# Attention with a shift read from a table, squares of the absorbed weights on ScalarE, and the query projection copied by VectorE and rounded by ScalarE

### What does this kernel compute?

```python
x = hidden                                   # (2, 1024, 512)
h = layernorm(x)
q = ((h @ Wq_c.T + bq_c) @ Wq_up.T + bq_up)  # 192 latents -> 32 heads of 128 + 64
kv = h @ Wkv_c.T + bkv_c                     # 64 latents + 64 rope columns
k = concat(kv_nope @ Wk_up.T + bk, kv_rope)  # v likewise
scores = einsum('bhqd,bhkd->bhqk', q, k) / sqrt(192)
o = einsum('bhqk,bhkv->bhqv', softmax(scores), v)
x = x + einsum('bhsv,Hv->bsH', o, Wo) + bo
x = x + ffn(layernorm(x))                    # three sign matrices, two relus
```

### Which lines change?

In `attention`, the shift of each score tile is made by one VectorE operation from `c_lift` and the maximum, where there were two; `c_lift` now holds the constant alone. VectorE makes the float32 copy of the projected queries, behind ScalarE's rounding of them, and TensorE and GpSimd wait for that copy. In `prepare`, the two maxima over the absorbed weights on VectorE go; ScalarE squares the high parts with a running sum behind the split, squares the latent weights in place of their absolute values, and takes square roots ahead of the query scale.

```diff
@@ prepare, GpSimd
-            nc.gpsimd.memset(wmax[:], 0.0).then_inc(const, 1)
+            nc.gpsimd.memset(wsum[:], 0.0).then_inc(wsum_clear, 1)
+            nc.gpsimd.memset(f32(split[1][:, :, 0, :]), 0.0).then_inc(wsum_clear, 1)
+            nc.gpsimd.memset(f32(split[1][0:QB, :, 2, :]), 0.0).then_inc(wsum_clear, 1)
@@ prepare, ScalarE
+            def squares(g, i):
+                act.wait_ge(split_done, g + 2)
+                act.wait_ge(squared, 2 * g + 3)
+                nc.scalar.activation(junk[0][:], f32(split[i][:, :, 0, :]), ACT.Square,
+                                     accum_out=wsum[:, 0, ds(g + 1, 1)]).then_inc(squared, 1)
+                nc.scalar.activation(junk[1][0:QB], f32(split[i][0:QB, :, 2, :]), ACT.Square,
+                                     accum_out=wsum[0:QB, 1, ds(g + 1, 1)]).then_inc(squared, 1)
...
                     read_absorbed(n, 0)
+                    squares(2 * n - 1, 1)
                     read_turned(nxt, (2, 3))
                     read_absorbed(n, 1)
+                    squares(2 * n, 0)
...
+            act.wait_ge(q_step, 2)
+            nc.scalar.activation(root[:], rooted[:], ACT.Sqrt).then_inc(roots_out, 1)
@@ prepare, VectorE
+                dve.wait_ge(squared, 2 * g + 1)
                 high, low = split[i][:, :, 0, :], split[i][:, :, 1, :]
-                v.reduce_max(wmax[:, ds(g, 1), 0], full[:, :, 0, :], AX.XY, apply_absolute_value=True)
-                v.reduce_max(wmax[0:QB, ds(g, 1), 1], full[0:QB, :, 1, :], AX.XY, apply_absolute_value=True)
...
             turns(dve, head, turn)
+            reach_of_queries()
             scale_of_queries()
...
-            v.tensor_scalar(keep["c_lift"][:].rearrange("p (n h u) -> p n u h", n=NB, h=NH),
-                            psA[:].rearrange("p (n u h) -> p n u h", n=NB, h=NH), LIFT, None, ALU.add)
+            v.scalar_tensor_tensor(out=keep["c_lift"][:], in0=keep["c_all"][:], scalar=LIFT, in1=keep["c_all"][:],
+                                   op0=ALU.add, op1=ALU.subtract)
@@ attention, GpSimd: low_q
-                pool.wait_ge(q_high, nxt + 1)
+                pool.wait_ge(q_copied, nxt + 1)
@@ attention, TensorE: unit 1, ahead of pv_high
-                            pe.wait_ge(q_high, g + 2)
+                            pe.wait_ge(q_copied, g + 2)
@@ attention, ScalarE: high_q
-                nc.scalar.activation(qef[i][:], O[:], ACT.Identity, bias=bias, scale=factor)
                 nc.scalar.activation(qeH[i][:], O[:], ACT.Identity, bias=bias, scale=factor).then_inc(q_high, 1)
@@ attention, VectorE
+            def copy_q(nxt, h, i):
+                dve.wait_ge(q_filled, nxt + 1)
+                dve.wait_ge(q_high, nxt + 1)
+                v.tensor_scalar(qef[i][:], O[:], keep["qscale"][:, 0:1], keep["beff"][:, ds(h, 1)],
+                                ALU.mult, ALU.add).then_inc(q_copied, 1)
...
                 def negated(u):
-                    v.scalar_tensor_tensor(out=top[:, col:col + 1], in0=mx[:, col:col + 1], scalar=keep["unscale"][:, 0:1],
-                                           in1=bias, op0=ALU.mult, op1=ALU.add).then_inc(top_ready, 1)
-                    dve.wait_ge(top_ready, 4 * g + u + 1)
-                    v.tensor_tensor(shift[:, col:col + 1], lifted, top[:, col:col + 1], ALU.subtract).then_inc(shift_ready, 1)
+                    v.scalar_tensor_tensor(out=shift[:, col:col + 1], in0=mx[:, col:col + 1], scalar=keep["unscale"][:, 0:1],
+                                           in1=keep["c_lift"][:, at], op0=ALU.mult, op1=ALU.subtract,
+                                           reverse1=True).then_inc(shift_ready, 1)
...
                 for u in range(UN):
                     ...
+                    if u == 1 and on and exists(g + 1):
+                        copy_q(g + 1, h + 1 if not isinstance(g, int) else (h + 1) % NH, 1 - par)
```

More of the change, by code:

```diff
@@ L101, in prepare @@
         power, scale, kbias, kinv = (sb(n, [P, 1]) for n in ("kv_power", "kv_scale", "kv_bias", "kv_inverse"))
-        wmax, wtop, reach = sb("w_max", [P, NH // HG, 2]), sb("w_top", [P, 2]), sb("q_reach", [P, 2])
+        wsum, rooted, root, reach = (sb(n, s) for n, s in (("w_squares", [P, 2, 1 + NH // HG]), ("root_of", [P, 4]), ("roots", [P, 4]), ("q_reach", [P, 2])))
+        junk = [sb(f"squares{i}", [P, HG, P]) for i in range(2)]
         btop, term, top, qpower = (sb(n, [P, 1]) for n in ("beff_top", "term_bound", "term_top", "q_power"))
@@ L124, in prepare @@
             sem(n) for n in ("wabs_ready", "bound_done", "bound_out", "power_out", "scale_out", "k_scaled"))
-        qbound_done, q_step, reach_done, term_turned, top_spread = (
-            sem(n) for n in ("qbound_done", "q_step", "reach_done", "term_turned", "top_spread"))
+        qbound_done, q_step, reach_done, term_turned, top_spread, squared, wsum_clear, roots_out, c_ready = (
+            sem(n) for n in ("qbound_done", "q_step", "reach_done", "term_turned", "top_spread", "squared", "wsum_clear",
+                             "roots_out", "c_ready"))
         wc_high, wc_ready, bsum_done, bsum_out, cT_done, cT_out, c_done = (
@@ L157, in _ @@
             nc.gpsimd.memset(ones_all[:], 1.0).then_inc(const, 1)
-            nc.gpsimd.memset(wmax[:], 0.0).then_inc(const, 1)
-            pool.wait_ge(const, 6)
+            pool.sem_inc(squared, 1)
+            pool.wait_ge(const, 5)
             nc.gpsimd.affine_select(out=ident[:], in_=ident[:], compare_op=ALU.not_equal, fill=1.0, base=0,
@@ L270, in head @@
             def head(n):
-                pe.wait_ge(const, 7)
+                pe.wait_ge(const, 6)
                 turned(n, range(UN))
@@ L313, in _ @@
             pe.wait_ge(wc_ready, 1)
+            pe.wait_ge(q_step, 1)
             mm(psA[0:NH, 0:1], bqk[:], ones[:], start=True, stop=True).then_inc(bsum_done, 1)
@@ L364, in head @@
             def head(n):
-                act.wait_ge(const, 6)
+                act.wait_ge(const, 5)
                 deviation(n)
@@ L371, in head @@
                 read_turned(n, range(UN))
-                nc.scalar.activation(wabs[:, :, P:3 * P], wl[:, :, P:3 * P], ACT.Abs).then_inc(wabs_ready, 1)
+                nc.scalar.activation(wabs[:, :, P:3 * P], wl[:, :, P:3 * P], ACT.Square).then_inc(wabs_ready, 1)
+                act.wait_ge(wsum_clear, 3)
+            def squares(g, i):
[5 more added lines that the diff above has]
+                                     accum_out=wsum[0:QB, 1, ds(g + 1, 1)]).then_inc(squared, 1)
             def read_projected(n, which):
@@ L398, in turn @@
                     read_absorbed(n, 0)
+                    squares(2 * n - 1, 1)
                     read_projected(n, (1,))
                     read_absorbed(n, 1)
+                    squares(2 * n, 0)
                     read_projected(n, (2,))
+                    squares(2 * n + 1, 1)
             turns(act, head, turn)
@@ L484, in reach_of_queries @@
             def reach_of_queries():
[L486 to L492, removed]
+                dve.wait_ge(squared, 2 * groups + 3)
+                v.reduce_max(rooted[:, 2:4], wsum[:], AX.X).then_inc(q_step, 1)
+                dve.wait_ge(roots_out, 1)
+                v.scalar_tensor_tensor(out=bound[:, 1:3], in0=root[:, 0:2], scalar=NORM_MAX, in1=pbabs[:, 1:3],
+                                       op0=ALU.mult, op1=ALU.add).then_inc(scale_out, 1)
                 dve.wait_ge(scale_out, 3)
-                v.scalar_tensor_tensor(out=reach[:, 0:1], in0=wtop[:, 0:1], scalar=bound[:, 1:2], in1=reach[:, 1:2],
+                v.tensor_tensor(reach[:, 1:2], root[:, 3:4], bound[:, 2:3], ALU.mult).then_inc(scale_out, 1)
+                dve.wait_ge(scale_out, 4)
+                v.scalar_tensor_tensor(out=reach[:, 0:1], in0=root[:, 2:3], scalar=bound[:, 1:2], in1=reach[:, 1:2],
                                        op0=ALU.mult, op1=ALU.add).then_inc(q_step, 1)
@@ L538, in turn @@
                 if nxt is None:
-                    reach_of_queries()
+                    dve.wait_ge(qbound_done, 1)
+                    v.tensor_copy(rooted[:, 0:2], psT[0][:, 0:2]).then_inc(q_step, 1)
                     dve.wait_ge(emptied, groups + 1)
@@ L558, in _ @@
             v.tensor_copy(keep["c_all"][:].rearrange("p (n h u) -> p n u h", n=NB, h=NH),
-                          psA[:].rearrange("p (n u h) -> p n u h", n=NB, h=NH))
-            v.tensor_scalar(keep["c_lift"][:].rearrange("p (n h u) -> p n u h", n=NB, h=NH),
-                            psA[:].rearrange("p (n u h) -> p n u h", n=NB, h=NH), LIFT, None, ALU.add)
+                          psA[:].rearrange("p (n u h) -> p n u h", n=NB, h=NH)).then_inc(c_ready, 1)
+            dve.wait_ge(c_ready, 1)
+            v.scalar_tensor_tensor(out=keep["c_lift"][:], in0=keep["c_all"][:], scalar=LIFT, in1=keep["c_all"][:],
+                                   op0=ALU.add, op1=ALU.subtract)
 def event(g, k):
@@ L592, in attention @@
         recip_row = [sb(f"recip_row{i}", [P, BLK]) for i in range(2)]
```

(17 more changed lines are left out.)

### What did one profiled run look like?

How to read it: one execution, slowest core, us unless ns; L and a number is a source line. 1 busy time by engine, 2 the same in 40 slices (tenths; PEclk the granted TensorE clock), 3 DMA queues, 4 the chain that set the end, 5 groups by cost and what they waited for, 6 DMA issues and landing times. The chain is left out here.

```text
span 2116.9 us, 38219 instructions
## 1 busy us (share of the span) xinstructions
PE 1948.3 (92%) x11020; PEld 1208.0 (57%) x11020; DVE 1838.8 (87%) x3000; ACT 1511.3 (71%) x2616; POOL 1237.3 (58%) x1345
## 2 busy tenths in 40 slices
PE   7889999999988899999999999999888898989799
PEld 5645555555555555555555555655555555555477
DVE  6669999999899999999899999898899999998674
ACT  4367777777777777777777777777677777777544
POOL 3236666666665656666656666666665555656620
PEclk9899999999999999999999999999999999999899
DMA  5421111111111111111111111111111111111201
GB/s 184 157 76 30 39 40 40 40 30 40 41 32 39 30 40 40 30 40 40 41 30 40 40 34 36 40 40 40 31 30 40 30 33 37 31 39 26 77 20 60
DMA packets 74311, 95.21 MB, mean 45 GB/s; under 512 B 25857, under 2 KB 48417, under 8 KB 74273
## 3 DMA queue, kind: packets, MB, share of 16 engines
q1 hardware_dynamic: 70176, 86.33, 15.9%
q0 software_dynamic: 4096, 8.40, 1.3%
HBM read 83.95 MB, written 10.75 MB: 45 GB/s over the span
## 5 line engine op out<-in xcount | busy, mean ns | idle before, releaser
L866 ACT ACTIVATE PTH<-X 128x512 f16<-128x512 f32 x1024 | 555.8, 596 | 233.1 <-PE X L775 233.1
L918 DVE TENSOR_TENSOR PTL<-X,PTH 128x512 f16<-128x512 f32 x1024 | 657.7, 683 | 54.2 <-ACT PTH L866 52.1
L883 ACT ACTIVATE prob<-S,shift,unscale 128x1024 f32<-128x1024 f32 x512 | 620.2, 1211 | 97.3 <-DVE shift L938 96.2
L775 PE MATMUL X<-ident,prob 128*128 128x128 f32 x4096 | 548.9, 277 | 122.6 <-ACT prob L883 122.6
L927 DVE TENSOR_REDUCE mx<-S 128x1 f32<-128x1024 f32 x512 | 621.6, 1214 | 11.2 <-PE S L795 11.2
L775 PEld LDWEIGHTS X<-ident,prob 128*128 128x128 f32 x4096 | 456.4, 141 | 286.5 <-ACT prob L883 146.9
L793 PE MATMUL S<-kvTH,qeH 128*128 128x512 f16 x1024 | 391.8, 383 | 2.8 <-POOL qeL L702 2.8
L794 PE MATMUL S<-kvTL,qeH 128*128 128x512 f16 x1024 | 392.2, 383 | 0.0
L795 PE MATMUL S<-kvTH,qeL 128*128 128x512 f16 x1024 | 392.2, 383 | 0.0
L737 POOL TENSOR_TENSOR onormH<-osum,recip_row 128x512 fp32r<-128x512 f32 x128 | 196.2, 1533 | 277.6 <-ACT osum L892 277.6
L938 DVE TENSOR_TENSOR shift<-c_lift,top 128x1 f32<-128x1 f32 x512 | 252.7, 494 | 57.2
(11 more groups left out here) (232 smaller groups left out, 2194.7 us busy)
## 6 DMA issues: line engine op xcount, KB each, us to landing
recip_row<-row_scratch SPq DMA_DIRECT2D x128, 256.0 KB, 4.2
weff<-weff_scratch SPq DMA_DIRECT2D x128, 192.0 KB, 4.1
wv<-in_wv POOLq DMA_DIRECT2D x128, 64.0 KB, 4.0
raw<-in_raw SPq DMA_DIRECT2D x8, 772.0 KB, 5.0
weff_scratch<-w_split SPq DMA_DIRECT2D x8, 768.0 KB, 5.1
x<-in_x SPq DMA_DIRECT2D x4, 1024.0 KB, 6.8
x_all<-in_x SPq DMA_DIRECT2D x3, 1024.0 KB, 6.8
out<-y SPq DMA_DIRECT2D x3, 1024.0 KB, 4.2
```

What stands on the lines that cost most here:

```text
L775: last = nc.tensor.transpose(X[:, k % 2, j * P:(j + 1) * P], prob[unit][:, tile * P:(tile + 1) * P], ident[:])
L866: nc.scalar.activation(PTH[p][:, part:part + 4, unit * P:(unit + 1) * P], X[:, k % 2, :].rearrange("p (k c) -> p k c", k=4), ACT.Copy).the ...
L883: nc.scalar.activation(prob[u][:], S[:, u % 2, :], ACT.Exp, bias=shift[:, col:col + 1], scale=keep["unscale"][:, 0:1], accum_out=rs[:, col ...
L918: v.tensor_tensor(PTL[p][at], X[:, k % 2, :].rearrange("p (k c) -> p k c", k=4), PTH[p][at], ALU.subtract).then_inc(low_out, 1)
```

### How fast was the old version?

| | before |
|---|---|
| time, median of 3 (lowest to highest) | 2106.07 us (2104.74 to 2110.47) |
| the profiled execution's own time | 2118.55 us |
| its span | 2116.9 us |
| TensorE (PE) busy | 1948.3 us, 92% |
| VectorE (DVE) busy | 1838.8 us, 87% |
| ScalarE (ACT) busy | 1511.3 us, 71% |
| GpSimd (POOL) busy | 1237.3 us, 58% |
| granted clock of TensorE, mean | 0.984 |

### What happened to the run time?

New time over old: 0.9258, so faster.

The changed kernel takes 1951.64 us (median of 4, 1948.49 to 1951.72), the kernel before 2106.75 us (median of 4, 2104.74 to 2110.47): ratio 0.9258, 95% interval 0.9242 to 0.9274, 155 us faster. The prediction was 2003 us with a range of 1950 to 2065 us; the measured time lies 2 us inside the lower end.

The account below looks back on a forecast made before the run. VectorE was taken to set the pace late, then TensorE at 13.7 us a head after the change. 2106 us less 105 in attention (115 less 10), plus 2 in preparation, gave 2003 us, 8 in 10 between 1950 and 2065 us.

Parts of the forecast that it names:

- the sum: Whole kernel: 2106 us, less 105 us in attention, plus 2 us in the preparation, giving 2003 us.
- VectorE sets the pace late, by its busy time: Late attention: VectorE busy 278.01 of 300 us, 14.3 us a head; TensorE 266.29, 13.7 us a head.
- The removed operation is worth 494 ns and 0.11 us of gap, 2.4 us a head: Attention, between maximum and exponential: removing one tiny VectorE operation per tile, four a head, saves 2.4 us a head.
- The copy costs 0.7 us and falls where VectorE waits anyway: Attention: one 128x512 copy from PSUM per head, 0.7 us, while VectorE waits for ScalarE's pass over the previous tile.
- ScalarE is behind both, so the 775 ns that it loses add nothing to the gain: Attention: ScalarE trails VectorE and TensorE; it loses a 775 ns pass, for which no gain was counted.
- TensorE's 13.7 us a head is then the bound, so a head takes 13.8 us: Attention: with VectorE at about 12.6 us, TensorE bounds; heads go from 14.7 to about 13.8 us, 115 us over 128.
- The 10 us taken off for a remainder in the chain: Attention: 10 us deducted from the 115 us gain for waits in a head's chain that don't shrink.
- The preparation, 2 us less to 5 us more: Ahead of attention: two maxima per group leave VectorE, ScalarE gains two squares, plus a square root; 2 us counted.
- The strongest other way: the surviving operation takes over the delay and the copy holds up the low parts: Attention: little saved, copy delays low parts and TensorE by 0.3 us a head, 2145 us; chance of slower 0.07.

### Why the forecast had the right direction and two thirds of the gain

The main cause of the 155 us: one operation in place of two between a row's maximum and its exponential stopped VectorE from waiting for GpSimd, and the copy's move took a ScalarE pass out of the way of the next exponential. The copy's move needed the single operation; the single operation helped by itself. One operation with the copy left on ScalarE measured 2035.57 us, 71 us under the kernel before; two operations with the copy on VectorE 2224.63 us, slower than the kernel before; both changes 1951.64 us.

The direction was forecast for a cause that was only in part the real one, and the time, 51 us under the forecast, lies 2 us inside its range. Over half of the gain, the 84 us of the copy's move, came from a step that the forecast gave no gain, so that the sum came near is in part luck.

- **VectorE sets the pace late, by its busy time.** Half right. It was the engine in the way, but not by load. Its operations on one column lasted over 0.9 us 176 times of 1,024, each ending with an operation of GpSimd. With GpSimd's normalising operations cut to 32 of 512 columns, which leaves out the rest of a head's output, and nothing else changed, the kernel before took 2033.09 us. Conversely 101 us more of VectorE's time, off the path, left the changed kernel at 1953.18 us, 1.5 us more.
- **The removed operation is worth 494 ns and 0.11 us of gap, 2.4 us a head.** The size came out: VectorE's busy time, the new copy included, fell by 1.8 us a head (1838.8 to 1608.9 us over 128), where 1.7 was forecast. But the 494 ns were no duration of that operation: with short GpSimd operations it took 198 ns on average and 0.16 us most often, the rest was waiting. An average of 494 ns for one column should have been read as two populations.
- **The copy costs 0.7 us and falls where VectorE waits anyway.** It cost 810 ns, and that it delays nothing held, as long as the shift is one operation. With two, the kernel with this copy took 2224.63 us, 209 of its 1,024 operations on one column lasted 0.9 us or more where it had been 176, and with GpSimd's operations short the same kernel took 1969.97 us, so most of the loss was this waiting.
- **ScalarE is behind both, so the 775 ns that it loses add nothing to the gain.** This failed. By busy share, 71%, it is behind; but its two passes of 0.78 us held back the exponential behind them, and TensorE with it. With both passes on ScalarE and the one operation in place, heads stayed at 13.9 to 14.0 us; with one pass they were 13.2 to 13.3 us. That 0.7 us a head is 84 us of the time.
- **TensorE's 13.7 us a head is then the bound, so a head takes 13.8 us.** This is the mis-sized term of the sum. A head took 13.3 us on average, and in the late window, where TensorE is recorded busy for 300.00 of 300 us, 13.2 us. So 13.7 us a head, from recorded busy time with modelled ends, was too high for a bound; probably because each matmul before a wait keeps its modelled tail, which no run isolates. That TensorE is the bound even now isn't shown: its weight loads still wait 57.7 us for the exponential (146.9 us before), so 13.2 us is itself an upper bound on what it needs. From 14.56 us to 13.33 us is 1.23 us a head, 156 us, against the 0.9 us and 115 us of the sum, which started from 14.7 us. The 10 us taken off for a remainder in the chain were not there either.
- **The preparation, 2 us less to 5 us more.** Outside that, though small: it gained 6.1 us. With the old preparation put back the kernel took 1957.74 us.
- **The strongest other way: the surviving operation takes over the delay and the copy holds up the low parts.** Its delay did not pass on: 2 of 512 shifts last 0.9 us or more. But that was a matter of where it falls: in 122 of 128 heads a shift starts 1.3 to 1.5 us into a GpSimd operation of 1.54 us and has little left to wait for. Nor did the copy hold up TensorE, whose matmuls have no recorded idle time in the late window. A kernel slower than the 2145 us of this way does exist, with two operations and the copy on VectorE, but that isn't the one that was forecast.

The Trainium skill, in Perfetto Trace Analysis, section "Tensor Engine Instruction (MATMUL, LD_WEIGHTS)", says that the end of a matmul in the profile is estimated from the instruction's size and a delay of SBUF, not observed. That agrees with 13.7 us of busy time in heads that can run in 13.2.

The runs do not separate how much of the last 18 us (two operations with short GpSimd operations against one with long ones, 1969.97 and 1951.64 us) is the second operation and how much the other timing of GpSimd. Two is also the only number of operations that was tried with short GpSimd operations, so what one operation and short GpSimd operations give together is open. Nor was it tried whether the spread of the kernel before, 2104.7 to 2130.8 us in all runs but one of 2139.0 us, against 1948.5 to 1951.7 us, comes from a varying number of long heads, which would fit.

### What carries over to other kernels?

When an operation on a single column averages several hundred ns, look at its instances: if the long ones end together with another engine's operations, they are waiting for that engine. Here fewer such operations (1951.64 against 2224.63 us) or shorter ones on the other engine (1969.97 us) took the wait away. Placing them earlier or an operand in PSUM may do so too, which wasn't tried. Judge an engine by what its order of work delays, not by its busy share: ScalarE was 71% busy and 0.78 us of it was worth 84 us. For a bound on TensorE, take the distance of starts in stretches without a wait: the recorded busy time gave 13.7 us a head where heads of 13.2 us were possible.

### What did the runs show of the hardware?

VectorE operations of one column with two operands in SBUF waited for the end of GpSimd's running operation: of the 176 that lasted 0.9 us or more, 173 took 1.2 to 1.6 us and the longest 5.02 us, where 0.16 to 0.33 us is usual. The profile shows the wait as duration, not as idle time. The maximum, which reads PSUM alone, stayed at 1214 ns. A kernel can fall into stretches of long heads and out of them: the same loop ran at 13.9 and at 15.8 us a head within one execution, with the long stretch starting anew at each of the four blocks of queries. And two changes can differ in sign together and alone: moving the copy to VectorE gained 84 us with one operation; with two operations the same copy stood in the slowest kernel of all, 2224.63 us.
